# Mixture-of-experts stage in one run of 46 tiles, its router matmuls moved, and the first operand copies signalled by chunk

## The chip, the cores and the metric

One core of one Trainium2 chip (TensorE, VectorE, ScalarE, GpSimd and the DMA queues of SyncE and GpSimd). The metric is the time of one execution on the device in microseconds; lower is better. In the profile TensorE is PE, VectorE DVE, ScalarE ACT, GpSimd POOL and SyncE SP.

## The reference

Two sequences of 1024 tokens with 128 features pass two layers. Every sub-layer is added to its input and reads a layer-normalised copy of it:

```python
x = x + attention0(layernorm(x))   # 16 query heads of 8, one shared key and value head, softmax
x = x + experts(layernorm(x))      # router 128 -> 8, the best 2 of 8 experts, silu(g) * u, inner size 256
x = x + attention1(layernorm(x))   # 16 heads, scores (1 + s + s*s/2), causal, RMS per head, then Wo
x = x + dense(layernorm(x))        # 128 -> 384 -> 128, silu gate, integer weights
```

The router takes a softmax over 8 logits, keeps the two largest and scales them to the sum 1. A token's output is the sum of its two experts' outputs with these weights. A token goes through no other expert.

## The kernel before

Tokens lie in 16 tiles of 128, four tiles are a chunk, eight tiles (chunks 0 and 1, or 2 and 3) are a half. All engines run one written order each; semaphores alone tie them.

**First attention** (`first_attention`): 16 units (chunk by group of four heads). In `unit(u)` (L896) TensorE goes over eight key tiles `kt`; for each it issues four score matmuls (L840, bf16), parts of the maxima of a later unit (L817, reduced by VectorE at L1139), and the value matmuls of the tile before (L849, fp32, in two halves). ScalarE takes the exponentials (L1034). The last maxima are done early in unit 14 (`UNITS - 2`), so in the rest of unit 14 and in unit 15 TensorE has only scores and values. In this tail stand the next stage's first steps: after `kt` 4 of unit 14 the transposes of normalised chunks 0 and 1 (L937), after `kt` 5 the router's logits for both chunks (L940, `Router.tensor`, L229: eight fp32 matmuls of eight columns, each two instructions), after `kt` 7 the counts (`tensor_counts`, L239 to L244). VectorE picks each token's two experts in 13 small chained steps (`vector_first`, `vector_second`), then finds starts and slots (`vector_starts`, `vector_spots`, eight steps) and each slot tile's owner. GpSimd scatters the half's rows to a sorted array in HBM with 16 indirect DMAs (L377). Chunk 3 is normalised only after the last unit.

**Experts** (`experts`, L1375): each half has 23 slot tiles of 128 sorted rows, each tile owned by one expert. For tile n TensorE transposes it (`turn`, L1442), multiplies by the gate and up weights (`gate_up`, L1448), transposes the hidden product (`turn_hidden`, L1456) and multiplies by the down weights (`down`, L1464). ScalarE does silu (L1535) and a copy (L1541), VectorE the slot copy (L1573), the product (L1579) and the copy of the output (`leave`, L1586), SP the store to HBM (L1423). The steps of neighbouring tiles are interleaved. The two halves are separate loops: the second begins with two turns, when the first has drained, and its tiles must have been loaded by `loads(1)` (L1412), which SP issues after the store of tile `LOAD_AFTER` (21) and after a wait for the second half's scatter. In the first half's loop stand the second half's router steps, one after another between tiles 1 to 9 (chunk 3's transposes, its copy, logits of chunks 2 and 3, first, second, counts, starts, spots, owners). GpSimd scatters half 1, waits for the stores of half 0, and gathers half 0's results with 16 indirect DMAs (L390). VectorE adds them to x from tile 29 on (`ADDS`, L397), normalises chunks 0 and 1 in one go (tile 40), TensorE transposes them and projects the first operands of the second attention (`build`, L462; m = 0, 1 for queries and keys of chunk 0, m = 2, 3 for chunk 1). Three builds lie in the loop and the fourth behind it; then come four value matmuls.

**Operand copies**: SP copies each build's parts into an arena in pieces (`copy_group`, L487; six DMAs for each build and group of heads, L492). `first_copies` takes groups 0, 1, 2 in turn, for each m = 0 to 3; groups 0 and 1 have a semaphore each for all four builds, so that the second attention's pair 0 waits for 24 copies.

**Second attention** (L1641): pairs of heads g = 0 to 15, each with 12 items (scores L1767, square L1861, weights L1929 and L1934, sums L1785). Items 0 to 3 of a pair read chunk 0 alone. GpSimd squares each result (L1697 to L1703), between which stand the last gathers and the low parts of later builds (L484).

## Time and profile before

| what | us |
|---|---|
| median of 3 runs (908.24 to 913.17) | 909.84 |
| the profiled execution | 910.99 |
| its span, first to last instruction | 909.2 |

```profile
PE 830.1 (91%) x5578; PEld 315.3 (35%) x5578; DVE 664.0 (73%) x1120; ACT 581.6 (64%) x1031; POOL 297.8 (33%) x337
## 2 busy tenths in 40 slices
PE   5799999999999999979898398899889999999897
DVE  5999999989999995136366479778575379778543
PEclk8579999999999997569899799999899998999999
```

The first line is each engine's busy time, its share of the span and its instructions. Each digit below is one of 40 equal slices of the span (22.7 us): 9 is 90% busy or more; for PEclk it is the clock that TensorE was granted, in tenths of 2.4 GHz. Slices 16 to 22 hold the end of the first attention and the experts.

### The profile page before, as it was taken

To read this page: it belongs to the slowest core of one execution; us is meant where nothing else is said; L and a number is where in the kernel's file an instruction comes from. 1 tells how busy PE (TensorE), PEld (TensorE's weight loads), DVE (VectorE), ACT (ScalarE), POOL (GpSimd) and SP (SyncE) were. 2 spreads that over 40 slices of the span, in tenths; PEclk is the share of its full clock that TensorE was granted. 3 is DMA by queue.
4 is the path that set the end of the run, shared out by engine and by line. 5 is a ranking of instruction groups with operands and counts; after the bars stand their busy time and mean duration, and the time that the engine had idled before them with its cause. 6 is when DMAs were issued, how large, how long until landed. Compare 5 with 4: busy or idle time off the path is not lost.

```text
span 909.2 us, 15880 instructions
## 1 busy us (share of the span) xinstructions
PE 830.1 (91%) x5578; PEld 315.3 (35%) x5578; DVE 664.0 (73%) x1120; ACT 581.6 (64%) x1031; POOL 297.8 (33%) x337
## 2 busy tenths in 40 slices
PE   5799999999999999979898398899889999999897
PEld 2122222232222223136465132233223622322396
DVE  5999999989999995136366479778575379778543
ACT  4079999889999996533345266767565277577522
POOL 2023024403001105503360465545443056344400
PEclk8579999999999997569899799999899998999999
DMA  2301414001123000121421232200220012000001
GB/s 58 41 2 29 84 27 84 6 2 25 20 86 135 2 2 6 56 60 54 123 82 30 74 101 61 69 25 10 66 66 1 1 48 67 26 1 1 0 1 47
DMA packets 46845, 38.15 MB, mean 42 GB/s; under 512 B 8496, under 2 KB 45296, under 8 KB 46704
## 3 DMA queue, kind: packets, MB, share of 16 engines
q1 hardware_dynamic: 44216, 32.48, 13.7%
q0 software_dynamic: 2048, 4.20, 1.6%
q10 hardware_dynamic: 504, 0.46, 0.4%
q8 instruction: 46, 0.75, 0.4%
q14 instruction: 31, 0.25, 0.1%
HBM read 14.50 MB, written 9.18 MB: 26 GB/s over the span
## 4 chain that ended last, share of the span: by engine, by line
PE 30%; SPq 10%; issue 7%; POOL 4%; DVE 2%; ACT 2%; DMA 2%; ACTq 0%; DVEq 0%; POOLq 0%
SPq L492 10%; PE bank L1785 8%; PE pair L1767 5%; PE pair L1448 5%; PE bank L1464 2%; PE pair L2043 2%; PE bank L1806 2%; PE bank L534 1%; PE bank L1798 1%; PE bank L2057 1%; ACT probs L1861 1%; POOL y_parts L1701 1%; PE bank L1456 1%; POOL tokens L390 1%; DMA second_arena<-parts 1%
## 5 line engine op out<-in xcount | busy, mean ns | idle before, releaser
L1139 DVE TENSOR_REDUCE tops<-pair 128x1 f32<-128x1024 f32 x256 | 296.0, 1217 | 18.5 <-PE pair L817 15.6
L1034 ACT ACTIVATE probs<-bank 128x512 f32<-128x512 f32 x512 | 275.9, 596 | 47.4 <-PE bank L840 43.1
L1861 ACT ACTIVATE probs<-pair 128x1024 f32<-128x1024 f32 x192 | 151.8, 807 | 90.3 <-PE pair L1767 89.3
L849 PE MATMUL bank<-probs,v_op 128*32 128x256 f32 x2048 | 174.2, 414 | 4.8 <-ACT work L1047 4.8
L840 PE MATMUL bank<-first_arena,k_op 59*128 59x512 bf16 x480 | 156.5, 402 | 0.0
L817 PE MATMUL pair<-k_op,first_arena 56*128 56x512 bf16 x480 | 149.7, 394 | 4.7 <-DVE tops L1139 2.8
L1934 DVE TENSOR_SCALAR probs<-probs 128x1024 f32<-128x1024 f32 (+3 forms) x160 | 109.3, 691 | 26.9 <-ACT probs L1861 26.3
L1785 PE MATMUL bank<-probs,xnT 128*64 128x512 f32 (+3 forms) x512 | 122.4, 558 | 2.8 <-DVE probs L1934 2.7
L1929 DVE SCALAR_TENSOR_TENSOR probs<-probs,tri 128x256 f32<-128x256 f32 x128 | 79.5, 621 | 54.4 <-ACT probs L1861 53.4
L1697 POOL TENSOR_TENSOR square_sb<-work 128x512 f32<-128x512 f32 x32 | 38.0, 1189 | 153.4 <-ACT work L1870 153.2
L849 PEld LDWEIGHTS bank<-probs,v_op 128*32 128x32 f32 x2048 | 41.5, 111 | 118.5 <-ACT probs L1034 66.8
L1767 PE MATMUL pair<-first_arena 96*128 96x512 bf16 (+1 forms) x192 | 50.2, 347 | 17.3 <-DMA first_arena<-early 8.5
L1250 POOL TENSOR_TENSOR x<-x,work 128x128 f32<-128x128 f32 x14 | 6.4, 457 | 181.6 <-issue 99.0
L840 PEld LDWEIGHTS bank<-first_arena,k_op 59*128 59x128 bf16 x480 | 30.5, 95 | 100.4 <-ACT probs L1034 83.6
L1701 POOL TENSOR_SCALAR y_parts<-square_sb 128x512 fp32r<-128x512 f32 x32 | 51.8, 1618 | 6.3 <-PE bank L1798 3.9
L1767 PE MATMUL pair<-second_arena 96*128 96x512 bf16 (+1 forms) x192 | 48.9, 337 | 5.3 <-ACT probs L1861 4.0
L1448 PE MATMUL pair<-gate_up_sb,slot_x 128*128 x92 | 52.3, 652 | 1.4 <-DVE slot_x L1573 0.6
L1703 POOL TENSOR_TENSOR y_parts<-square_sb,y_parts 128x512 fp32r<-128x512 f32 x32 | 45.3, 1416 | 2.7
L1579 DVE TENSOR_TENSOR work<-work,pair 128x256 f32<-128x256 f32 x46 | 19.3, 419 | 36.2 <-ACT work L1535 36.0
L1535 ACT ACTIVATE work<-pair 128x256 f32<-128x256 f32 x46 | 17.7, 384 | 40.3 <-PE pair L1448 40.3
L1785 PE MATMUL bank<-probs,work 128*64 128x256 f32 (+2 forms) x192 | 41.8, 514 | 0.8 <-DVE probs L1934 0.7
L1785 PEld LDWEIGHTS bank<-probs,xnT 128*64 128x64 f32 x512 | 26.1, 138 | 41.1 <-issue 23.7
(225 smaller groups left out, 1037.6 us busy)
## 6 DMA issues: line engine op xcount, KB each, us to landing
first_arena<-parts SPq DMA_DIRECT2D x85, 64.0 KB, 2.6
second_arena<-parts SPq DMA_DIRECT2D x96, 32.0 KB, 2.0
second_arena<-parts SPq DMA_DIRECT2D x48, 64.0 KB, 2.6
sorted_y<-work SPq DMA_DIRECT2D x46, 64.0 KB
first_arena<-parts SPq DMA_DIRECT2D x72, 32.0 KB, 2.0
x<-x_in SPq DMA_DIRECT2D x4, 256.0 KB, 3.2
gate_up_sb<-gate_w SPq DMA_DIRECT2D x8, 128.0 KB, 4.3
gate_up_sb<-up_w SPq DMA_DIRECT2D x8, 128.0 KB, 4.2
```

What stands on the lines that cost most here:

```text
L492: queue.dma_start(self.arenas[half][DF * i:DF * (i + 1), which, first:last, CH * c:CH * (c + 1)], self.slot(m)[DF * first:DF * last, produ ...
L817: mm = nc.tensor.matmul(pair_banks[turn_of_maximum(n) % 2][:, half, :], query_rows(u, h, MROW)[:, P * t:P * (t + 1)], k_op[row_tile(h, MRO ...
L840: nc.tensor.matmul(ring_bank("score", n)[:, :], k_op[row_tile(h, KROWS), key:key + P], query_rows(u, h, KROWS), start=True, stop=True).the ...
L849: mm = nc.tensor.matmul(banks[2][32 * h:32 * h + 32, cols], v_op[:, tile, :], probs[:, 2 * (kt % 2) + h // 2, h % 2, cols], start=(kt == 0 ...
L1034: nc.scalar.activation(probs[:, 2 * (kt % 2) + h // 2, h % 2, :], bank[:, :], ACT.Exp, scale=SCALE0 / COPIES0).then_inc(s_exp, 1)
L1139: nc.vector.tensor_reduce(tops[:, u, t, h:h + 1], pair_banks[turn % 2][:, :, :], axis=AX.XY, op=ALU.max).then_inc(s_red, 1)
L1448: nc.tensor.matmul(gate_up_banks[n % 2], slot_x[:, n % 3, :], weights.gate_up[:, bass.DynSlice(owner, 1), :], start=True, stop=True).then_ ...
L1767: mm = nc.tensor.matmul(pair_banks[i % 2][:, h, q0:CH], op[:, 1, head, P * kt:P * (kt + 1)], op[:, 0, head, CH * c + q0:CH * (c + 1)], sta ...
L1785: mm = nc.tensor.matmul(banks[c][DV1 * h:DV1 * (h + 1), q0:CH], values.tiles[kt][:, column + DV1 * h:column + DV1 * (h + 1)], probs[:, i % ...
L1861: nc.scalar.activation(probs[:, i % 4, :, q0:CH], pair_banks[i % 2][:, :, q0:CH], ACT.Square, bias=1.0, scale=0.25).then_inc(s_square, 1)
L1929: mm = nc.vector.scalar_tensor_tensor(out=diagonal, in0=diagonal, scalar=1.0, in1=tri[:].unsqueeze(1).to_broadcast([P, 2, P]), op0=ALU.add ...
L1934: mm = nc.vector.tensor_scalar(tile[:, :, q0:CH], tile[:, :, q0:CH], 1.0, None, ALU.add)
```

## The change

Five edits. (1) In the tail of the first attention the logits of chunk 0 are issued within `kt` 5 and those of chunk 1 within `kt` 6 of unit 14, between the value matmuls' first half and the third score matmul; the counts go from the end of `kt` 7 into `kt` 0 of unit 15. (2) The second half's router: TensorE issues chunk 2's logits, chunk 3's transposes and chunk 3's logits ahead of the first tile; VectorE copies chunk 3, does the first two slot copies, and then all 13 picking steps ahead of the first product. Counts, starts and slots come at tile 1, owners at tile 3. (3) The two loops become one over 46 tiles, without the drain and the two turns between; `LOAD_AFTER` goes from 21 to 18. (4) Normalising and transposing chunks 0 and 1 is split over two tiles, and all four builds lie in the loop, one tile earlier; the router's gates for half 1 come after the four value copies. (5) The first operand copies of group 0 have one semaphore for builds 0 and 1 and one for 2 and 3, and group 1 a third. Pair 0 waits for the first at item 0 and for the second at item 4.

```diff
--- before.py
+++ after.py
@@ -433,7 +433,7 @@
         self.s_proj, self.s_hi, self.s_rest, self.s_mid, self.s_lo = (
...
+        self.s_group = [sem(f"s_b_group{n}") for n in range(3)]
         self.extra = None
...
@@ -449,11 +449,11 @@
...
-            for n in range(2):
+            for n in range(len(self.s_group)):
                 self.wait_group(engine, n)
 
     def wait_group(self, engine, n):
-        engine.wait_ge(self.s_group[n], OPERAND_COPIES * self.FIRST)
+        engine.wait_ge(self.s_group[n], OPERAND_COPIES * (self.FIRST if n == 2 else self.FIRST // 2))
 
     def tensor_project(self, pe, m, bank):
...
@@ -497,7 +497,7 @@
         for n in range(len(self.GROUPS)):
...
-                self.copy_group(queue, m, n, self.s_group[n] if n < 2 else self.s_copied[m])
+                self.copy_group(queue, m, n, (self.s_group[m // 2], self.s_group[2], self.s_copied[m])[n])
...
@@ -724,7 +724,7 @@
...
-    NEXT_TURN, NEXT_LOGITS, NEXT_COUNTS, NEXT_EXP = 4, 5, 7, 0
+    NEXT_TURN, NEXT_LOGITS, NEXT_COUNTS, NEXT_EXP = 4, {5: 0, 6: 1}, 0, 0
...
@@ -923,6 +923,10 @@
...
+                if u == UNITS - 2 and kt in NEXT_LOGITS:
+                    router.tensor(pe, 0, NEXT_LOGITS[kt], next_logits)
+                if last and kt == NEXT_COUNTS:
+                    router.tensor_counts(pe, 0, next_logits)
                 scores(u, kt, 2)
...
@@ -935,11 +939,6 @@
...
                         next_norm.tensor(pe, c, norm_banks)
-                if u == UNITS - 2 and kt == NEXT_LOGITS:
-                    for c in range(2):
-                        router.tensor(pe, 0, c, next_logits)
-                if u == UNITS - 2 and kt == NEXT_COUNTS:
-                    router.tensor_counts(pe, 0, next_logits)
...
@@ -1391,6 +1390,8 @@
...
+    route_bank = spare_banks[0]
...
@@ -1398,14 +1399,14 @@
...
-    LOAD_AFTER = 21
+    LOAD_AFTER = 18
     OWNERS = 4
 
-    TURN3, COPIED, LOGITS, FIRST, SECOND, COUNTS, STARTS, SPOTS = 1, 2, 3, 4, 5, 6, 7, 8
+    COUNTS, SPOTS, OWNED = 1, 1, 3
 
     ADDS = {6: 0, 7: 1, 8: 2, 9: 3, 11: 4, 12: 5, 14: 6, 15: 7}
-    STATISTICS, RSTD, NORMALISE, TURN, EXP = {10: 0, 15: 1}, 16, 17, 18, 16
-    BUILD = {20: 0, 21: 1, 22: 2}
+    STATISTICS, RSTD, NORMALISE, TURN = {10: 0, 15: 1}, 16, {17: 0, 18: 1}, {18: 0, 19: 1}
+    BUILD = {19: 0, 20: 1, 21: 2, 22: 3}
     BUILD_BANKS, VALUE_BANKS = (task_bank, spare_banks[0]), (spare_banks[1], down_bank)
 
...
@@ -1466,7 +1467,7 @@
...
         def build(m):
-            pe.wait_ge(next_norm.low, 2)
+            pe.wait_ge(next_norm.low, m // 2 + 1)
             pe.wait_ge(s_wparts, 3)
...
@@ -1487,42 +1488,35 @@
                 skip_runtime_bounds_check_because="an owner counts the true ones of seven comparisons")
             return list(values_of)
 
-        following = load_owners(0, 0)
-        for h in range(2):
-            base = S * h
-            owners = following
-            for s in range(2):
-                turn(base + s)
-            for s in range(S):
-                if s % OWNERS == OWNERS - 2 and len(owners) < S:
-                    owners += load_owners(h, len(owners))
-                if h == 0 and s == S - 1:
-                    following = load_owners(1, 0)
-                gate_up(base + s, owners[s])
-                if s >= 2:
-                    down(base + s - 2, owners[s - 2])
-                if s + 2 < S:
-                    turn(base + s + 2)
-                if s:
-                    turn_hidden(base + s - 1)
-                if h == 0:
-                    if s == TURN3:
-                        norm.tensor(pe, 3, spare_banks)
-                    if s == LOGITS:
-                        for c in (2, 3):
-                            router.tensor(pe, 1, c, task_bank)
-                    if s == COUNTS:
-                        router.tensor_counts(pe, 1, task_bank)
-                else:
-                    if s == TURN:
-                        for c in range(2):
-                            next_norm.tensor(pe, c, spare_banks)
-                    if s in BUILD:
-                        build(BUILD[s])
-            down(base + S - 2, owners[S - 2])
-            turn_hidden(base + S - 1)
-            down(base + S - 1, owners[S - 1])
-        build(3)
+        router.tensor(pe, 1, 2, route_bank)
+        norm.tensor(pe, 3, spare_banks)
+        router.tensor(pe, 1, 3, route_bank)
+        owners = load_owners(0, 0)
+        for n in range(2):
+            turn(n)
+        for n in range(2 * S):
+            h, s = divmod(n, S)
+            if s % OWNERS == OWNERS - 2 and len(owners) < S * (h + 1):
+                owners += load_owners(h, len(owners) - S * h)
+            if n == S - 1:
+                owners += load_owners(1, 0)
+            gate_up(n, owners[n])
+            if n == COUNTS:
+                router.tensor_counts(pe, 1, route_bank)
+            if n >= 2:
+                down(n - 2, owners[n - 2])
+            if n + 2 < 2 * S:
+                turn(n + 2)
+            if n:
+                turn_hidden(n - 1)
+            if h:
+                if s in TURN:
+                    next_norm.tensor(pe, TURN[s], spare_banks)
+                if s in BUILD:
+                    build(BUILD[s])
+        down(2 * S - 2, owners[2 * S - 2])
+        turn_hidden(2 * S - 1)
+        down(2 * S - 1, owners[2 * S - 1])
         pe.wait_ge(s_y, 2 * S)
         for n in range(4):
...
@@ -1541,28 +1535,25 @@
             nc.scalar.activation(hidden_t[:, n % 2, :], hidden_bank[:, 0:DFF0], ACT.Copy).then_inc(s_htcopy, 1)
 
         norm.scalar_rstd(act, 3)
-        for h in range(2):
-            base = S * h
-            for s in range(S):
-                silu_of(base + s)
-                if s:
-                    hidden_copy(base + s - 1)
-                if h:
-                    if s == RSTD:
-                        nc.scalar.preload_act_table_set(LN_EXP)
-                        next_norm.scalar_rstd_several(act, 0, 2)
-                        router.scalar_exp(act, 1)
-                    if s == TURN + 1:
-                        for c in range(2):
-                            next_norm.scalar_high(act, c, spare_banks[c], tokens)
-                    if s - 1 in BUILD:
-                        operands.scalar_high(act, BUILD[s - 1], BUILD_BANKS[BUILD[s - 1] % 2])
-                    if s - 2 in BUILD:
-                        operands.scalar_middle(act, BUILD[s - 2])
-            hidden_copy(base + S - 1)
-        for m in (2, 3):
-            operands.scalar_high(act, m, BUILD_BANKS[m % 2])
-            operands.scalar_middle(act, m - 1)
+        for n in range(2 * S):
+            h, s = divmod(n, S)
+            silu_of(n)
+            if n:
+                hidden_copy(n - 1)
+            if h:
+                if s == RSTD:
+                    nc.scalar.preload_act_table_set(LN_EXP)
+                    next_norm.scalar_rstd_several(act, 0, 2)
+                    router.scalar_exp(act, 1)
+                if s in TURN:
+                    next_norm.scalar_high(act, TURN[s], spare_banks[TURN[s]], tokens)
+                if s - 1 in BUILD:
+                    operands.scalar_high(act, BUILD[s - 1], BUILD_BANKS[BUILD[s - 1] % 2])
+                if s - 2 in BUILD:
+                    operands.scalar_middle(act, BUILD[s - 2])
+        hidden_copy(2 * S - 1)
+        operands.scalar_high(act, 3, BUILD_BANKS[1])
+        operands.scalar_middle(act, 2)
         operands.scalar_middle(act, 3)
...
@@ -1588,52 +1579,43 @@
         dve.wait_ge(s_results, UNITS)
         norm.statistics(dve, 3)
         norm.normalise(dve, 3)
-        for h in range(2):
-            base = S * h
-            for s in range(2):
-                slot_copy(base + s)
-            for s in range(S):
-                product(base + s)
-                if s >= 2:
-                    leave(base + s - 2)
-                if s + 2 < S:
-                    slot_copy(base + s + 2)
-                if h == 0:
-                    if s == COPIED:
-                        norm.vector_copy(dve, 3, spare_banks)
-                    if s == FIRST:
-                        router.vector_first(dve, 1, task_bank)
-                    if s == SECOND:
-                        router.vector_second(dve, 1)
-                    if s == STARTS:
-                        router.vector_starts(dve, 1, task_bank)
-                    if s == SPOTS:
-                        router.vector_spots(dve, 1, task_bank)
-                    if s == SPOTS + 1:
-                        router.vector_owners(dve, 1)
-                        router.vector_shift(dve, 1)
-                else:
-                    if s in ADDS:
-                        dispatch.vector_add(dve, 0, ADDS[s])
-                    if s in STATISTICS:
-                        next_norm.statistics(dve, STATISTICS[s])
-                    if s == NORMALISE:
-                        dve.wait_ge(dispatch.s_scatter, dispatch.scattered(0))
-                        for c in range(2):
-                            next_norm.normalise(dve, c)
-                    if s == TURN + 1:
-                        for c in range(2):
-                            next_norm.vector_low(dve, c, spare_banks[c], tokens)
-                    if s - 1 in BUILD:
-                        operands.vector_rest(dve, BUILD[s - 1], BUILD_BANKS[BUILD[s - 1] % 2])
-            leave(base + S - 2)
-            leave(base + S - 1)
-            if h:
-                for m in (2, 3):
-                    operands.vector_rest(dve, m, BUILD_BANKS[m % 2])
-                router.vector_gates(dve, 1)
+        norm.vector_copy(dve, 3, spare_banks)
+        for n in range(2):
+            slot_copy(n)
+        router.vector_first(dve, 1, route_bank)
+        router.vector_second(dve, 1)
+        for n in range(2 * S):
+            h, s = divmod(n, S)
+            product(n)
+            if n >= 2:
+                leave(n - 2)
+            if n + 2 < 2 * S:
+                slot_copy(n + 2)
+            if h == 0:
+                if s == SPOTS:
+                    router.vector_starts(dve, 1, route_bank)
+                    router.vector_spots(dve, 1, route_bank)
+                if s == OWNED:
+                    router.vector_owners(dve, 1)
+                    router.vector_shift(dve, 1)
+            else:
+                if s in ADDS:
+                    dispatch.vector_add(dve, 0, ADDS[s])
+                if s in STATISTICS:
+                    next_norm.statistics(dve, STATISTICS[s])
+                if s in NORMALISE:
+                    dve.wait_ge(dispatch.s_scatter, dispatch.scattered(0))
+                    next_norm.normalise(dve, NORMALISE[s])
+                if s in TURN:
+                    next_norm.vector_low(dve, TURN[s], spare_banks[TURN[s]], tokens)
+                if s - 1 in BUILD:
+                    operands.vector_rest(dve, BUILD[s - 1], BUILD_BANKS[BUILD[s - 1] % 2])
+        leave(2 * S - 2)
+        leave(2 * S - 1)
+        operands.vector_rest(dve, 3, BUILD_BANKS[1])
         for n in range(4):
             values.vector_copy(dve, n, VALUE_BANKS[n % 2])
+        router.vector_gates(dve, 1)
 
...
@@ -1808,15 +1790,17 @@
             mm.then_inc(s_o, 1)
 
         def pair(g):
-            if g < 2:
-                operands.wait_group(pe, g)
+            if g == 1:
+                operands.wait_group(pe, 2)
             elif g == 2:
                 for m in range(operands.FIRST):
                     operands.wait_copied(pe, m)
-            elif g % GROUP_PAIRS == 0:
+            elif g and g % GROUP_PAIRS == 0:
                 for m in range(g, g + 4):
                     operands.wait_copied(pe, m)
             for i in range(N):
+                if g == 0 and i in (0, LAST[0]):
+                    operands.wait_group(pe, i // LAST[0])
                 scores(g, i)
 
                 if i >= LAG:

```

## Rows read from the trace of the kernel before

**Rows 1.** Windows view, whole stretches: PE, PEld, DVE, ACT, POOL busy, clock, DMA, GB/s.
```profile
341.60:345.40 3.80, 3.80 (x40) 0.89 (x40) 2.36 (x2) 3.35 (x8) 1.31 (x6) 1.00 0.03 6
...
352.00:353.00 1.00, 1.00 (x13) 0.29 (x10) 0.86 (x5) 1.00 (x4) 0.92 (x2) 0.80 0.04 13
...
356.00:390.00 34.00, 34.00 (x187) 6.71 (x188) 7.91 (x37) 19.13 (x38) 15.63 (x16) 0.50 0.24 73
```

**Rows 2.** Timeline, TensorE: start, us, engine, line, op, shapes.
```profile
182.23 1.95 PE L802 MATMUL bank<-wv_sb,xnT 128*128 128x8 f32 x16
...
343.74 0.64 PE L849 MATMUL bank<-probs,v_op 128*32 128x256 f32 x8
...
344.84 0.64 PE L849 MATMUL bank<-probs,v_op 128*32 128x256 f32 x8
...
348.64 1.95 PE L229 MATMUL pair<-rw_sb,xnT 128*128 128x8 f32 x16
...
350.52 0.39 PE L883 MATMUL bank<-ident,neg_parts 128*12 128x128 bf16 x4
```

**Rows 3.** Windows view behind the block of L802, and at the seam.
```profile
185.40:188.70 3.30, 3.30 (x24) 0.53 (x20) 2.33 (x3) 2.26 (x5) 0.00 (x0) 0.50 0.02 5
188.80:192.20 3.40, 3.40 (x42) 1.24 (x40) 3.08 (x4) 2.85 (x7) 0.00 (x0) 1.00 0.00 0
...
448.20:451.50 3.30, 2.21 (x4) 1.10 (x5) 0.58 (x2) 0.00 (x0) 0.00 (x0) 0.50 1.03 289
```

**Rows 4.** Timeline: first and last of 13 picking steps, the first load.
```profile
350.63 0.22 DVE L275 TENSOR_TENSOR router_logit<-pair,rb_sb 128x64 f32<-128x64 f32 x1 [3.24 <-PE pair L229]
...
354.72 0.23 DVE L294 TENSOR_TENSOR router_chosen<-router_sel 128x64 bf16<-128x64 f32 x1
...
383.86 2.12 SPq L1416 DMA_DIRECT2D tokens<-sorted_x  x4
```

**Rows 5.** Timeline: entry into the experts.
```profile
397.93 1.12 DVE L106 TENSOR_SCALAR late_rows<-x,mv,rstd 128x128 f32<-128x128 f32 x4 [0.67 <-DVE mv L96]
...
399.63 1.95 PE L1448 MATMUL pair<-gate_up_sb,slot_x 128*128 x2
...
409.29 1.10 PE L1448 MATMUL pair<-gate_up_sb,slot_x 128*128 x2
...
416.17 1.10 PE L1448 MATMUL pair<-gate_up_sb,slot_x 128*128 x2
```

**Rows 6.** Timeline: tile 20, the seam, the first gather.
```profile
439.08 1.02 PE L1448 MATMUL pair<-gate_up_sb,slot_x 128*128 x2
...
440.71 1.02 PE L1448 MATMUL pair<-gate_up_sb,slot_x 128*128 x2
...
440.90 0.28 DVE L1586 COPY work<-bank 128x128 f32<-128x128 f32 x1
...
446.21 2.16 SPq L1416 DMA_DIRECT2D probs<-sorted_x  x4
...
448.81 0.48 PE L1442 MATMUL bank<-ident,probs 128*128 128x128 f32 x1 [1.84 <-DMA probs<-sorted_x]
...
455.09 0.99 POOL L390 DMA_INDIRECT tokens<-sorted_y,spot  x1 [13.56 <-DMA sorted_y<-work]
```

**Rows 7.** Timeline: the last gather, the add that needs it.
```profile
474.04 0.94 POOL L390 DMA_INDIRECT tokens<-sorted_y,spot  x1 [0.30 <-issue]
...
477.66 0.73 DVE L397 SCALAR_TENSOR_TENSOR x<-tokens,gates,x 128x128 f32<-128x128 f32 x2
```

**Rows 8.** Timeline: operand copies, pair 0, low part of build 4.
```profile
500.32 7.67 SPq L492 DMA_DIRECT2D first_arena<-parts  x12
...
517.69 1.23 PE L1767 MATMUL pair<-first_arena 96*128 96x512 bf16 x4 [8.51 <-DMA first_arena<-early]
...
548.27 1.21 POOL L484 TENSOR_TENSOR parts<-work,parts 128x512 bf16<-128x512 f32 x1
```

**Rows 9.** The chain that ended last, around 575 us: start, us, what.
```profile
572.89 2.41 DMA second_arena<-parts
```

More of the change, by code:

```diff
@@ L435, in __init__ @@
         self.s_copied = [sem(f"s_b_copied{m}") for m in range(BUILDS // 2)]
-        self.s_group = [sem(f"s_b_group{n}") for n in range(2)]
+        self.s_group = [sem(f"s_b_group{n}") for n in range(3)]
         self.extra = None
```

## The prediction

> **What bounds the kernel now.** I read the windows of the tail of the first attention first, then the timeline of the experts tile by tile, then the chain that ended last. Three things set the time between 340 and 575 us.
>
> First, TensorE's clock. In the tail of the first attention, with the maxima gone, it ran at 2.4 GHz as long as only scores and values (and the transposes) were issued; behind the logits and the four small transposes of the negated maxima it fell between 352 and 353 to 1.2 GHz and stayed there for all of 356 to 390 [rows 1, 2]. A half step (two scores, eight value instructions) took 1.10 us at the upper level (343.74 to 344.84) [rows 2]. At the lower one 34.00 us held 187 instructions, 20 of them counts and transposes by the code, so 16.7 half steps of ten of 2.0 us [rows 1].
>
> Second, a serial entry: chunk 3 is normalised until 399.05, and the first gate-up matmul starts at 399.63, at the lower clock (1.95 us for what takes 1.02 later) [rows 5, 6].
>
> Third, the seam between the halves: tile 20 starts at 439.08, one tile's pitch is 1.63 us, but the next half's first turn waits until 448.81 for a load issued at 446.21, and the first gather starts at 455.09 [rows 6]. Behind it GpSimd sets the pace: 16 gathers at 1.26 us, the last issued at 474.04; VectorE's add that needs it stands at 477.66 [rows 7]. From 500.32 SP's issue rate sets the pace (12 copies in 7.67 us, 0.64 each), up to the copy that lands at 575.30 and lets ScalarE go on [rows 8, 9]. What follows 575 depends on nothing earlier, so I sum up the shift of that point.
>
> **Tail logits apart, counts later.** The instructions are the same, 16 for the logits, now in two blocks of eight (1.95 / 2 = 1.0 us each), one half step before and one behind the negated transposes (0.39) [rows 2]. On the path this is worth nothing by itself. It is worth much if the clock stays up. The trace has no block of eight. It has a block of 16 of the same shape alone (L802, 1.95 us), and the clock fell behind it too, though the maxima were in the stretch then; with them it was back by 188.8 [rows 2, 3], without them it was not for 34 us and more [rows 1]. In the new order 1.0 + 0.4 + 1.0 us of thin work lie within 4.6 us, where 2.3 us lay together before. I take it that the clock still falls. Bounds: 0 and -15 us (first rival).
>
> The Trainium skill, page "TensorE: Matmul & The Clock Gate", section "A second HAM failure mode: psum-queue depth-cycling", says that short idles between groups of matmuls are enough to make the clock drop and return. It speaks against two thinner blocks saving the clock. By it the time is the forecast's; if it does not hold for blocks of this size, the first rival's.
>
> With the clock down the counts come two half steps later, some 3 us; the first scatter and its load (issued at 383.86 before) move to about 387, and are still hidden by the 399.05 [rows 4, 5]: 0. If the clock stays up they are no longer hidden; that is in the rival.
>
> **Entry.** From 399.05: last transpose and copy of chunk 3, 1.1; chunk 3's eight logit instructions at half speed, 1.3 (1.0 at full speed by rows 2); owner registers 0.2; two turns and slot copies, 1.6; 13 picking steps at 0.27, 3.5 (350.63 to 354.95 is 4.3 with GpSimd at work beside it, which is not so here; 4.3 is the upper end) [rows 4]; product 0.4; counts, a turn and a hidden turn before gate-up 2, 1.4. That makes gate-up 2 start at 408.5. TensorE idles about 2 us of these while VectorE picks, so tiles 2 and 3 still run at 1.2 GHz, 3.4 us each (double the 1.63): tile 4 starts at 415.3, where it started at 409.29: +6.0. Ends: +3 if the clock is up at once, +9 if two more tiles are slow.
>
> **Steps taken out of the tiles.** Tile 4 to tile 7 took 6.88 us where three pitches are 4.89 [rows 5, 6]: -2.0 for picking, counts, starts and slots. Starts, slots and owners come back at tiles 1 and 3 beside slow matmuls, counted above. Tile 20 so starts 4.0 later, at 443.1. The removed steps could be hidden wholly by slack: then only -1.
>
> **The seam.** No drain. But the load now comes behind the store of tile 18, whose copy out starts 1.8 us behind gate-up 20 (440.90 against 439.08); issue 0.7 later, landing 2.6 later (446.21 to 448.81) [rows 6]: 5.1 after gate-up 20. The turn of tile 23 would be wanted one pitch and 1.3 after gate-up 20, 2.9. So a wait of 2.2 us stays. Gate-up 24 comes 4 x 1.63 + 2.2 + 0.3 = 9.0 after gate-up 20 (13.0 before), the copy out of tile 22, which the gather needs, 1.8 behind that, its store issued and landed 2.7 later: the first gather 13.5 after gate-up 20. Before it was 16.0 [rows 6]: -2.5. The gather starts at 456.6, 1.5 later than before. Ends: 0 and -5 (store landing between 0.5 and 4). The scatter of half 1 begins about 411 and ends 21 us later plus landing, 434, before tile 18 is stored: it holds nothing.
>
> That wait of 2.2 us is an idle in a dense run. At the old seam TensorE idled 1.84 us after the drain [rows 6], and the clock stood at 0.50 behind it [rows 3]. I price it at an even chance of one slow tile, 1.63 / 2: +0.8; ends 0 and +6.5 (four slow tiles, the slower rival).
>
> **From the gather to the last store.** The last gather lands 22 us behind the first start, and before it held the add at 477.66 with only about 0.3 us to spare [rows 7]. In the new run VectorE reaches this add some 3 us too early, so the gather decides and what the seam gained for tiles 24 to 37 is not passed on: -0.2. Split normalising saves about 1 us at tile 42, but the first build, earlier by a tile, waits for VectorE's low part and takes it back; four builds in the loop cost what three and one behind did. -0.2, ends -2 and +1. The last store, right before SP's copies at 500.32 [rows 8], moves by +4.0 - 2.5 + 0.8 - 0.4 = +1.9.
>
> **Copies signalled by chunk.** SP's 72 first copies are not fewer. 12 copies let items 0 to 3 run from about 10 us behind SP's start (7.67 + 2.0) instead of 17.4 (517.69) [rows 8]; item 4 waits for 24 as before. Pair 0 is then some 3 us ahead, and with it its first result, the second gathers and the low part of build 4, which ended at 549.48 and released SP [rows 8]. SP itself is free at 500.32 + 47.1 (72 at 0.64 and its pauses) = 547.4. So the gain is cut at 549.5 - 547.4 = -2.1, and it passes the landing at 575.30 whole, as SP works without a gap there [rows 9]. If low part 4 is not early: 0; it cannot be over -2.1, as SP then decides. The gates' steps, now behind the value copies, lie in the wait for the copies: 0.
>
> **Sum.** 0 + 6.0 - 2.0 - 2.5 + 0.8 - 0.4 - 2.1 = -0.2 us. Against the profiled execution's 910.99 us (its span 909.2, and 1.8 around it that stays) that is 910.8; it lay 1.1 above the median of the runs, 909.84, so the forecast is 909.7, rounded to 909.5. Its own range, terms' ends taken singly, is 905.5 to 913.5.
>
> **Rivals.**
> (a) The clock stays at 2.4 GHz through the tail. For it: steps without logits kept it (341.6 to 345.4) [rows 1], and each block is half as long; against it: L802. 16.7 half steps at 1.10 instead of 2.0 save 15.0, less about 2 for ScalarE's extra work at unit 15, plus 2 for 352.6 to 356: -15.0. The first turn, at 401.6 by the entry's terms (399.05 + 1.1 + 1.3 + 0.2), would be ready at 386.6; the first load, issued a little before 383.86 and landed 2.6 later, about 386, takes nothing back. 909.5 - 15.0 = 894.5.
> (b) The clock survives the logits and falls at the counts and ScalarE's result copy in unit 15: five half steps at 1.10 instead of 2.0, -4.5, 905. For it: the counts are 16 thin matmuls more in one place; against it: (a)'s own against.
> (c) Slower: the wait at the turn of tile 23 lets the clock fall for four tiles at 3.26 instead of 1.63, +6.5 less the 0.8 counted: 915.2. It decides from a wait of some 2 us on. Against it: the old seam had a drain and the idle, this has a wait alone.
>
> **How the numbers follow.** Chances: forecast 0.45, (a) 0.29, (b) 0.13, (c) 0.13. One measurement can tell 0.5% (4.5 us) from no change. Faster by that: (a), most of (b), a tenth of the forecast: 0.43. Slower: (c) and a little of the forecast: 0.14. Within: 0.43. The range reaches from below (a) to (c): 892 to 915; the forecast's own is 905.5 to 913.5.
>
> **What would show it.** Clock 0.50 in the windows from 353 to 390; gate-up 4 at about 415 and gate-up 20 at about 443; a wait near 2 us for the load at the turn of tile 23; adds waiting for gathers at tiles 29 and 31; 72 copies by SP in one piece with the next 72, no gap. A clock of 1.00 at 360 to 370 and a first gate-up before 390 make the forecast wrong and (a) right.

## The result, and the profile after it

The changed kernel takes 888.16 us (median of four runs, 887.57 to 888.73), the kernel before 909.8: a ratio of 0.9757, 95% interval 0.9729 to 0.9786. That is 21.6 us faster, where I had said 0.3. The time lies outside my range of 892 to 915. The profiled execution took 888.58 us, its span is 886.8.

The page of the changed kernel: its span, TensorE's line, the granted clock in 40 slices, and the chain by engine.

```profile
span 886.8 us, 15886 instructions
PE 811.7 (92%) x5578; PEld 313.7 (35%) x5578; DVE 664.6 (75%) x1120; ACT 580.9 (66%) x1031; POOL 295.9 (33%) x337
PEclk9579999999999999989999689999999999999999
PE 24%; SPq 17%; issue 7%; POOL 3%; DMA 2%; DVE 2%; ACT 1%; DVEq 0%; POOLq 0%; ACTq 0%
```

The windows view of the changed kernel, columns as in [rows 1]. The first four windows are those of [rows 1, 3].

```profile
185.40:188.70 3.30, 3.30 (x40) 0.80 (x44) 3.27 (x3) 3.23 (x7) 0.00 (x0) 1.00 0.02 5
341.60:345.40 3.80, 3.80 (x40) 1.55 (x36) 1.69 (x3) 3.26 (x6) 1.85 (x5) 1.00 0.02 6
352.00:353.00 1.00, 1.00 (x18) 0.27 (x10) 1.00 (x1) 0.98 (x3) 0.95 (x1) 1.00 0.00 0
356.00:390.00 34.00, 28.55 (x237) 11.71 (x233) 16.98 (x73) 19.95 (x40) 15.63 (x16) 0.90 0.26 76
487.50:504.00 16.50, 10.68 (x31) 3.32 (x33) 4.30 (x10) 4.33 (x7) 3.90 (x5) 0.50 0.27 72
```

The clock did not fall in the tail. Before, 356 to 390 stood at 0.50, 1.2 GHz [rows 1]; here it is 1.00, 2.4 GHz, up to 381.4, and the 0.90 is the stretch from 381.4 to 388.3. The last row is where the clock now is low: TensorE waits for SP's copies there, and SP, not TensorE, sets the pace.

The timeline of the changed kernel in the tail: start, us, engine, line, operation. It answers to [rows 2, 4].

```profile
346.66 1.06 PE L229 MATMUL pair<-rw_sb,xnT 128*128 128x8 f32 x8
348.64 0.39 PE L883 MATMUL bank<-ident,neg_parts 128*12 128x128 bf16 x4
350.10 1.06 PE L229 MATMUL pair<-rw_sb,xnT 128*128 128x8 f32 x8
```

The three thin pieces (thin: matmuls of eight columns, or with twelve columns of weights) are those I forecast, 1.06, 0.39 and 1.06 us within 4.5 us. The clock stays up behind them.

The same view at the entry, at tiles 20 to 22, at the first gather and at SP's copies, against [rows 5 to 9].

```profile
379.88 1.11 DVE L106 TENSOR_SCALAR late_rows<-x,mv,rstd 128x128 f32<-128x128 f32 x4 [0.66 <-DVE mv L96]
382.26 1.85 PE L229 MATMUL pair<-rw_sb,xnT 128*128 128x8 f32 x8 [0.88 <-DVE xnT L141]
385.12 1.99 PE L1449 MATMUL pair<-gate_up_sb,slot_x 128*128 x2
388.66 0.22 DVE L294 TENSOR_TENSOR router_chosen<-router_sel 128x64 bf16<-128x64 f32 x1
389.03 0.19 PE L239 MATMUL pair<-router_chosen,before 128*128 128x64 bf16 x1 [0.32 <-DVE router_chosen L294]
390.20 1.12 PE L1449 MATMUL pair<-gate_up_sb,slot_x 128*128 x2
393.98 1.02 PE L1449 MATMUL pair<-gate_up_sb,slot_x 128*128 x2
421.93 1.02 PE L1449 MATMUL pair<-gate_up_sb,slot_x 128*128 x2
423.56 1.02 PE L1449 MATMUL pair<-gate_up_sb,slot_x 128*128 x2
424.42 2.15 SPq L1417 DMA_DIRECT2D probs<-sorted_x  x4
427.07 0.33 PE L1443 MATMUL bank<-ident,probs 128*128 128x128 f32 x1 [2.05 <-DMA probs<-sorted_x]
427.79 1.12 PE L1449 MATMUL pair<-gate_up_sb,slot_x 128*128 x2 [0.17 <-DVE slot_x L1564]
436.53 0.99 POOL L390 DMA_INDIRECT tokens<-sorted_y,spot  x1 [24.05 <-DMA sorted_y<-work]
447.92 0.74 DVE L397 SCALAR_TENSOR_TENSOR x<-tokens,gates,x 128x128 f32<-128x128 f32 x2 [2.02 <-DMA tokens<-sorted_y,spot]
480.66 7.66 SPq L492 DMA_DIRECT2D first_arena<-parts  x12
490.05 1.23 PE L1749 MATMUL pair<-first_arena 96*128 96x512 bf16 x4 [6.31 <-DMA first_arena<-parts]
524.69 1.20 POOL L484 TENSOR_TENSOR parts<-work,parts 128x512 bf16<-128x512 f32 x1
527.72 47.96 SPq L492 DMA_DIRECT2D second_arena<-parts  x72
```

The table sets these points beside those of before, with the two experiments that exchange the tail alone (below). All columns are profiled executions, in us from the start of the span.

| point | before | tail undone in the changed kernel | tail edit alone | changed |
|---|---|---|---|---|
| chunk 3 normalised | 399.05 | 399.50 | 380.75 | 380.99 |
| gate-up 4 | 409.29 | 412.77 | 393.63 | 393.98 |
| gate-up 20 | 439.08 | 440.72 | 423.52 | 421.93 |
| first gather | 455.09 | 455.81 | 439.23 | 436.53 |
| first copy of build 0 | 500.32 | 499.25 | 484.69 | 480.66 |
| first copy of build 4 | 549.50 | 546.23 | 535.33 | 527.72 |
| end of the span | 909.2 | 905.8 | 893.3 | 886.8 |

Of 22.4 us of span, 18.1 are there when chunk 3 is normalised, before any step that I had priced at anything but zero.

### The profile page after: what moved, and what is told of

Read it like the earlier page. It is cut to its first block, busy times and chain, and to the rows that moved or that the text cites. A ratio compares the mean times of both kernels' runs of the same rounds, so it can differ in the third digit from the quotient of the medians.

```text
span 886.8 us, 15886 instructions
## 1 busy us (share of the span) xinstructions
PE 811.7 (92%) x5578; PEld 313.7 (35%) x5578; DVE 664.6 (75%) x1120; ACT 580.9 (66%) x1031; POOL 295.9 (33%) x337
## 4 chain that ended last, share of the span: by engine, by line
PE 24%; SPq 17%; issue 7%; POOL 3%; DMA 2%; DVE 2%; ACT 1%; DVEq 0%; POOLq 0%; ACTq 0%
SPq L492 17%; PE bank L1767 7%; PE pair L1749 3%; PE pair L1449 3%; PE pair L2027 2%; PE bank L1788 2%; PE bank L1465 1%; PE bank L534 1%; PE bank L2041 1%; POOL tokens L390 1%; PE bank L1780 1%; DMA second_arena<-parts 1%; ACT probs L1845 1%; POOL y_parts L1683 1%; PE bank L1457 1%
## 5 line engine op out<-in xcount | busy, mean ns | idle before, releaser
L1138 DVE TENSOR_REDUCE tops<-pair 128x1 f32<-128x1024 f32 x256 | 295.8, 1217 | 17.4 <-PE pair L817 14.6
L849 PE MATMUL bank<-probs,v_op 128*32 128x256 f32 x2048 | 164.7, 394 | 5.1 <-ACT work L1046 5.1
L840 PE MATMUL bank<-first_arena,k_op 59*128 59x512 bf16 x480 | 148.1, 382 | 0.0
L1918 DVE TENSOR_SCALAR probs<-probs 128x1024 f32<-128x1024 f32 (+3 forms) x160 | 111.4, 704 | 30.1 <-ACT probs L1845 29.7
L1767 PE MATMUL bank<-probs,xnT 128*64 128x512 f32 (+3 forms) x512 | 124.4, 566 | 3.5 <-DVE probs L1918 3.5
L1913 DVE SCALAR_TENSOR_TENSOR probs<-probs,tri 128x256 f32<-128x256 f32 x128 | 76.0, 594 | 49.8 <-ACT probs L1845 48.8
L1449 PE MATMUL pair<-gate_up_sb,slot_x 128*128 x92 | 49.7, 623 | 1.9 <-DVE work L1570 0.7
L390 POOL DMA_INDIRECT tokens<-sorted_y,spot x32 | 31.4, 982 | 33.2 <-DMA sorted_y<-work 24.1
L1570 DVE TENSOR_TENSOR work<-work,pair 128x256 f32<-128x256 f32 x46 | 19.3, 419 | 30.0 <-ACT work L1529 29.8
```

The source lines that it names most:

```text
L840: nc.tensor.matmul(ring_bank("score", n)[:, :], k_op[row_tile(h, KROWS), key:key + P], query_rows(u, h, KROWS), start=True, stop=True).the ...
L849: mm = nc.tensor.matmul(banks[2][32 * h:32 * h + 32, cols], v_op[:, tile, :], probs[:, 2 * (kt % 2) + h // 2, h % 2, cols], start=(kt == 0 ...
L1138: nc.vector.tensor_reduce(tops[:, u, t, h:h + 1], pair_banks[turn % 2][:, :, :], axis=AX.XY, op=ALU.max).then_inc(s_red, 1)
L1449: nc.tensor.matmul(gate_up_banks[n % 2], slot_x[:, n % 3, :], weights.gate_up[:, bass.DynSlice(owner, 1), :], start=True, stop=True).then_ ...
L1767: mm = nc.tensor.matmul(banks[c][DV1 * h:DV1 * (h + 1), q0:CH], values.tiles[kt][:, column + DV1 * h:column + DV1 * (h + 1)], probs[:, i % ...
L1913: mm = nc.vector.scalar_tensor_tensor(out=diagonal, in0=diagonal, scalar=1.0, in1=tri[:].unsqueeze(1).to_broadcast([P, 2, P]), op0=ALU.add ...
```

## The experiments

One fact has to stand first, since every comparison needs it. **Executions of one kernel fall into two kinds.** The kernel before ran 38 times in all. 34 took 907.0 to 915.4 us (median 910.2), with a mean granted clock of at most 0.931 where it is listed. Four took 893.0, 894.4, 894.5 and 897.0 us, with 0.942 to 0.954. The second kind looks as if the clock had never fallen in the tail; none of these four was profiled, but every profiled execution below with such a mean clock has 1.00 there, and every one with 0.927 or less has 0.50. So the kind of an execution without a profile is inferred from its mean clock. I therefore count executions of each kind and compare medians within a kind. One execution of the kernel with the counts alone moved took 1232.2 us, with a mean clock of 0.554; it is left out, and its cause is not known.

**Tail edit alone, in the kernel before.**

```diff
-    NEXT_TURN, NEXT_LOGITS, NEXT_COUNTS, NEXT_EXP = 4, 5, 7, 0
+    NEXT_TURN, NEXT_LOGITS, NEXT_COUNTS, NEXT_EXP = 4, {5: 0, 6: 1}, 0, 0
...
+                if u == UNITS - 2 and kt in NEXT_LOGITS:
+                    router.tensor(pe, 0, NEXT_LOGITS[kt], next_logits)
+                if last and kt == NEXT_COUNTS:
+                    router.tensor_counts(pe, 0, next_logits)
                 scores(u, kt, 2)
```

> The kernel before with the tail edit alone: the eight logit matmuls of each chunk in the middle of key tiles 5 and 6 of unit 14, the counts in the middle of key tile 0 of unit 15. Theory (two thin blocks of 1.06 us do not bring TensorE's clock down, one of 1.95 us with the small transposes behind it did): chunk 3 is normalised 17 to 18 us earlier than in the kernel before, at about 381, and the time is 909.8 - 17.5 = 892.3, some 4 us above the changed kernel. Rival (the tail's edit is not what holds the clock; something in the rest of the change or the phase of a single execution does): clock 0.50 from 353 to 390 as before, 908 to 911.

Measured: 896.2 us (893.9 to 900.5), four of four with the clock kept, chunk 3 normalised at 380.75. Its windows row of the tail:

```profile
356.00:380.00 24.00, 19.56 (x180) 5.85 (x178) 11.18 (x51) 18.34 (x38) 15.63 (x16) 1.00 0.13 45
```

The theory held for the clock and for chunk 3; the time is 3.9 us above the 892.3 expected. It is 1.8 us above the four lucky executions of the kernel before (median 894.5), so that the clock is all that the edit is seen to bring.

**The tail of before, in the changed kernel** (the same lines taken back).

> The changed kernel with the tail of before: both chunks' logits together at the end of key tile 5, the counts at the end of key tile 7 of unit 14. Theory: the clock falls behind them as in the kernel before and the time comes to 888.2 + 17.2 to 20 (the entry then runs at the lower clock too, where my first forecast had it at +6.0 against the +2.75 of the changed kernel) = 905.5 to 909.5. Rival: 888.2, clock 1.00.

Measured: 908.1, 902.7 and 905.3 us with mean clocks of 0.925 to 0.928, and one of 888.1 with 0.951. Timeline rows, and the windows row of the tail, of its profiled execution (908.1):

```profile
347.79 1.95 PE L229 MATMUL pair<-rw_sb,xnT 128*128 128x8 f32 x16
349.67 0.39 PE L883 MATMUL bank<-ident,neg_parts 128*12 128x128 bf16 x4
412.77 1.02 PE L1450 MATMUL pair<-gate_up_sb,slot_x 128*128 x2
```

```profile
356.00:380.00 24.00, 24.00 (x136) 5.08 (x138) 7.67 (x37) 13.57 (x28) 14.66 (x15) 0.50 0.11 39
```

In 24 us TensorE gets 136 instructions through at 0.50 and is never idle; with the tail edit it gets 180 through, and has 4.4 us to spare. The three fallen executions have a median of 905.3, just below the 905.5 to 909.5 expected; the fourth, with the clock kept, takes what the changed kernel takes. This run is also my forecast's own case, the change with the clock down. I use it for that below.

**One half of the tail edit at a time, in the kernel before.** The logits apart with the counts left at key tile 7 (run twice), and the counts moved with the logits left together.

```diff
# logits alone
+    NEXT_TURN, NEXT_LOGITS, NEXT_COUNTS, NEXT_EXP = 4, {5: 0, 6: 1}, 7, 0
# counts alone
+    NEXT_TURN, NEXT_LOGITS, NEXT_COUNTS, NEXT_EXP = 4, 5, 0, 0
```

> The kernel before with the logits apart (one chunk in the middle of key tile 5, one of key tile 6) and the counts left at the end of key tile 7. Theory (it is the single block of 16 logit matmuls): 892.3, as with the whole tail edit. Rival 1 (it is the counts' place, some 3 us behind the logits): clock 0.50 as before, 909.8. Rival 2 (the clock survives the logits and falls at the counts, one and a half key tiles later): half level from about 356 on, 907 or so.

> The kernel before with the logits apart and the counts left at key tile 7 of unit 14, once more, for a profile of its usual execution. Eleven executions so far: one at 896.6 us with a mean clock of 0.949, ten at 905.5 to 912.1, most of these with 0.932 to 0.936, where the kernel before has 0.920 to 0.930. Theory (the apart logits no longer bring the clock down, the counts behind them do): in its usual execution the clock stays 1.00 past the second block and falls at the counts, some 5 us later than in the kernel before (352.6), at 357 to 360; 905 to 908. Rival (it falls at the logits as before and the difference lies elsewhere): half level from 350 to 353 on.

> The kernel before with the counts moved to the middle of key tile 0 of unit 15, and both chunks' logits left together at the end of key tile 5. Theory (the block of 16 logit matmuls brings the clock down by itself): clock 0.50 behind it as before, and the counts come later at the slow clock, 909.8 to 911. Rival (the clock falls for the logits but comes back, and only the counts behind them kept it down): half level for one short stretch of some 3.4 us, then 1.00: 909.8 - 15.5 = 894.

Counts alone: 909.0 to 915.3, nine of nine fallen. So the block of 16 logits does it without the counts at key tile 7 behind it. Logits alone: three of thirteen kept the clock (894.5, 896.6, 898.3), ten did not (905.5 to 912.1). The theory that the logits are the whole cause fell with this. Of the ten, seven have a mean clock of 0.932 to 0.936, above the 0.920 to 0.931 of the kernel before. A later fall, at the counts, would give that; both profiled executions happen to be of the kind that kept it, so where the others fall is not shown. For a clock kept in every execution both parts of the edit are needed, and it is open how the counts act.

**Dose, in the changed kernel.** Chunk 1's logits one half step behind chunk 0's, and each chunk's logits issued twice in their place.

```diff
# closer: chunk 1 at the end of key tile 5, not in the middle of 6
+                if u == UNITS - 2 and kt in NEXT_LOGITS:
+                    router.tensor(pe, 0, 1, next_logits)
# twice
-        for t in range(TPC * c, TPC * (c + 1)):
+        for t in [*range(TPC * c, TPC * (c + 1))] * times:
```

> The changed kernel with chunk 1's logits one half step behind chunk 0's instead of in the next key tile: 2 x 1.06 us of thin matmuls within about 3.3 us instead of 4.5, the counts at unit 15 as in the changed kernel. Theory (density of thin work in a stretch): some executions fall again, 904 to 906, clock 0.50 from about 353 on. Rival (two blocks are enough, however near): 888, clock 1.00.

> The changed kernel with each chunk's eight logit matmuls issued twice in their place, the second time over the same values: two blocks of 2.1 us instead of 1.06, still in two key tiles. Theory (the amount of thin work in one place decides, not that the chunks are apart): the clock falls behind one of them, and 888.2 + 2.1 + 16 = 904 to 908, clock 0.50 from about 353 on. Rival (being apart is enough, or the counts' place alone mattered): 888.2 + 2.1 = 890.3, clock 1.00.

Closer: 907.9 us with a mean clock of 0.926, and 889.95 with 0.952: one of each kind. Twice: 911.6 and 914.7, both fallen, above the 904 to 908 expected. The timeline of the closer one's profiled execution (907.9) with its windows row of the tail, and then those of the doubled one:

```profile
346.48 1.06 PE L229 MATMUL pair<-rw_sb,xnT 128*128 128x8 f32 x8
348.57 1.06 PE L229 MATMUL pair<-rw_sb,xnT 128*128 128x8 f32 x8
349.56 0.39 PE L883 MATMUL bank<-ident,neg_parts 128*12 128x128 bf16 x4
356.00:380.00 24.00, 24.00 (x135) 5.07 (x138) 7.71 (x37) 13.61 (x28) 13.05 (x14) 0.50 0.10 33
```

```profile
347.67 1.99 PE L229 MATMUL pair<-rw_sb,xnT 128*128 128x8 f32 x16
351.40 0.63 PE L883 MATMUL bank<-ident,neg_parts 128*12 128x128 bf16 x4
353.94 3.58 PE L229 MATMUL pair<-rw_sb,xnT 128*128 128x8 f32 x16
356.00:380.00 24.00, 24.00 (x134) 6.30 (x137) 9.48 (x45) 12.02 (x24) 8.55 (x9) 0.50 0.07 23
```

In the doubled one the four small transposes already take 0.63 us instead of 0.39, and the second block 3.58 instead of 1.99: one block of 1.99 us was enough. In the closer one the clock was down from 350.4. That fits the amount of eight-column work in one place as what counts, and not whether the chunks have a place each; both runs have only two executions.

| logits | counts | kept / all | us, kept | us, fallen |
|---|---|---|---|---|
| 16 together | key tile 7 | 4 / 38 | 893.0 to 897.0 | 907.0 to 915.4 |
| 16 together | unit 15 | 0 / 9 | | 909.0 to 915.3 |
| 16 together, changed kernel | key tile 7 | 1 / 4 | 888.1 | 902.7 to 908.1 |
| 16 and 16, changed kernel | unit 15 | 0 / 2 | | 911.6, 914.7 |
| 8 and 8, a half step apart, changed kernel | unit 15 | 1 / 2 | 890.0 | 907.9 |
| 8 and 8, a key tile apart | key tile 7 | 3 / 13 | 894.5 to 898.3 | 905.5 to 912.1 |
| 8 and 8, a key tile apart, four kernels | unit 15 | 28 / 28 | 883.8 to 900.5 | none |

The four kernels of the last line are the changed one, the tail edit alone, and the two experiments below, first copies as before and load queued earlier. Seven of the 28 executions were profiled, and all seven have 1.00 in the tail; the others count by their mean clock, 0.942 to 0.955.

**The changed kernel again**, twice, for the share of executions that keep the clock.

> The changed kernel again, unchanged, beside the kernel before. The executions so far fall in two groups by TensorE's clock in the tail: the kernel before was at 907 to 915 us with a mean clock of 0.920 to 0.930 in 17 of 19 executions, and at 894.5 and 897.0 with 0.947 and 0.952 in two. Theory (the fall depends on where an execution's clock decisions land on the thin block, and two apart blocks leave none of them low enough): all executions of the changed kernel near 888, none over 892. Rival (it is a matter of luck in both kernels, only with other odds): one or more of them near 904 with a mean clock under 0.935.

> The changed kernel a third time, for the share of executions that keep the clock and to compare the next kernel with. Theory: all of them keep it (12 of 12 over the three calls), 887 to 891; the kernel before keeps it in about one of ten. Rival (luck in both kernels): at least one near 904.

Measured: 890.2 us (887.3 to 891.5) and 888.2 (888.1 to 889.0); with the first four, 12 of 12 kept, median 888.5.

**First copies signalled as before**, in the changed kernel, run twice.

```diff
-                self.copy_group(queue, m, n, (self.s_group[m // 2], self.s_group[2], self.s_copied[m])[n])
+                self.copy_group(queue, m, n, self.s_group[n] if n < 2 else self.s_copied[m])
...
-            if g == 1:
-                operands.wait_group(pe, 2)
+            if g < 2:
+                operands.wait_group(pe, g)
```

> The changed kernel with the first copies signalled as in the kernel before: pair 0 waits for all 24 copies of its heads' group, pair 1 for the other 24. Theory: pair 0 starts 7.6 us later, its first result, the gathers behind it and the low part of build 4 with it, and SP, free 47.1 us after its first copy, waits for that part: 2.1 us by my forecast, 3.8 by the gap of the run with the tail edit alone (531.6 to 535.3). So 888.2 + 2.1 to 3.8 = 890.3 to 892.0. Rival (something else releases build 4, or the loss is taken back before the end): within 0.5 us of 888.2.

> The changed kernel with the first copies signalled by heads' group as before, again beside the changed kernel. In the first run SP's first copy of build 4 came 48.96 us behind its first copy of build 0, in the changed kernel 46.86 to 47.06, but the medians were 890.5 and 890.2. Theory (the 2.0 us reach the end): 1 to 2.5 us over the changed kernel. Rival (they are taken back by the waits behind 575 us): within 0.5 us of it.

Measured: 890.5 beside the changed kernel's 890.2, and 891.6 beside its 888.2. Two timeline rows of the first:

```profile
498.69 1.23 PE L1749 MATMUL pair<-first_arena 96*128 96x512 bf16 x4 [14.21 <-DMA first_arena<-early]
530.37 10.13 SPq L492 DMA_DIRECT2D second_arena<-parts  x16
```

Pair 0 waits 14.21 us instead of 6.31, and SP's first copy of build 4 comes 48.96 us behind its first of build 0 (530.37 - 481.41); in the second run 49.73. In the three profiled executions of the changed kernel it is 47.06, 46.86 and 47.42. So the edit is worth 1.9 to 2.3 us at this point, the low end of the theory. At the end the two runs differ, 0.3 and 3.4 us; all eight executions against the eight beside them make 2.6 us (891.3 and 888.7). From build 4 to the end of the span takes 356.8 and 359.4 us in these two, and 357.0 and 356.6 in the changed kernels beside them: code that is the same varies there by more than the edit is worth. That it reaches the end is likely, and not shown to better than a few us.

**The load of the second half queued two tiles earlier**, in the changed kernel.

```diff
-    LOAD_AFTER = 18
+    LOAD_AFTER = 16
```

> The changed kernel with the second half's load queued behind the store of tile 16 instead of 18. In the changed kernel tile 22 starts 4.23 us behind tile 21 because the turn of tile 23 waits for this load, issued at 424.42; it would be issued at about 420.3 and land before the turn. Theory (the wait is on the path: tile 22's store starts the gathers, and the last gathers the end of the stage): first gather 2.4 us earlier (434.1), the last store and all behind it 1.5 to 2.4 us earlier, 885.8 to 886.7. Rival (GpSimd's gathers and VectorE's work behind them absorb it, or a fuller stretch moves a fall of the clock): 888.2 within 0.5.

Measured: 885.0 us (883.8 to 885.4), where the changed kernel beside it took 890.2 (887.3 to 891.5); 885.8 to 886.7 was expected. It is the fastest of all, below both kernels. Its timeline:

```profile
422.76 1.02 PE L1449 MATMUL pair<-gate_up_sb,slot_x 128*128 x2
424.40 1.02 PE L1449 MATMUL pair<-gate_up_sb,slot_x 128*128 x2
426.15 1.12 PE L1449 MATMUL pair<-gate_up_sb,slot_x 128*128 x2
434.79 0.99 POOL L390 DMA_INDIRECT tokens<-sorted_y,spot  x1 [21.46 <-DMA sorted_y<-work]
478.36 7.66 SPq L492 DMA_DIRECT2D first_arena<-parts  x12
```

Tile 22 follows tile 21 by 1.75 us instead of 4.23. The first gather comes 12.0 us behind gate-up 20 instead of 14.6, and the first copy 43.6 behind the gather (44.1): the 2.5 us of the wait were on the path, as the theory said. The medians differ by 5.1 us, or by 3.4 from the 888.5 of all twelve executions of the changed kernel; the trace accounts for 3.1 (first copy of build 0, 55.6 us behind gate-up 20 against 58.7).

## Why the prediction was wrong, step by step

**The clock in the tail: the step that failed.** "I take it that the clock still falls." I had one comparison, the block of 16 at L802 [rows 2, 3], and took its fall to hold for two blocks of half its length. The trace had no such block, as I wrote, and the bounds of 0 and -15 us stood beside the term; but I took the end at 0 as the likeliest and gave the other 0.29. The runs show that the difference from L802 decides: one block of 1.99 us brought the clock down, two of 1.06 us a half step apart did so in one execution of two, a key tile apart with the counts out of the way in none of 28. L802 was moreover a comparison that held for one execution: in half of the profiles the clock does not fall behind it (last section). With this, rival (a) came true in its mechanism; its time, 894.5, was 6.3 us too high, most of it from the tail itself (3.1) and the entry (3.3). Rival (b), a fall at the counts, did not come in any of the 28.

**The rule that I leaned on.** The Trainium skill, page "TensorE: Matmul & The Clock Gate", section "A second HAM failure mode: psum-queue depth-cycling", has short idles between groups of matmuls as what makes the clock swing. I took it to speak against the thinner blocks, which does not follow: it is about idles, and the blocks leave none in the profile. Nor do the runs agree with it here. With the tail edit TensorE was busy 19.56 of 24.00 us and kept 2.4 GHz; without it, busy 24.00 of 24.00, it had 1.2 GHz. What stood before the fall was a run of eight-column matmuls, in which the profile counts the engine as busy all the time.

**The size of (a): -15.0 forecast, -18.1 measured** up to chunk 3's normalising. From the transposes of chunks 0 and 1 it was 53.6 us before (345.41 to 399.05) and is 36.45 now (344.54 to 380.99): 17.2. I had counted the half steps from 356 to 390 and left out the last transposes and value matmuls behind them, which also ran at half speed: 2.99 us before (390.58 to 393.57) and 1.66 now (373.86 to 375.52). That is 1.3 of the 2.2 us; the rest I can put only on the two corrections of about 2 us that I let cancel; no run splits them. Behind these matmuls nothing changed, 5.5 us to chunk 3 in both. Another 0.9 is luck: in this execution the clock did not fall behind L802. The transposes start at 344.3 to 344.6 in the profiles where it did not, whatever the kernel, and at 345.2 to 345.6 where it did.

**Entry: +6.0 forecast, +2.75 measured** (10.2 us from chunk 3 to gate-up 4 before, 13.0 now), and +3.0 in the run with the clock down. The chain up to gate-up 2 was right: 9.45 us forecast, 9.2 measured, the 13 picking steps in 3.3. The mistake is tiles 2 and 3, which I ran at 1.2 GHz because I had TensorE idle for about 2 us while VectorE picks. Gate-ups 0 and 1, at half speed, filled that time (385.12 to 388.71): TensorE idled 0.32 us, and the clock was back at 388.3. This was the lower end that I had named.

**Steps out of the tiles: -2.0 forecast, -1.84 measured** (gate-up 4 to 20: 29.79 and 27.95). Right.

**Seam: -2.5 and +0.8 forecast, -1.4 measured.** The wait at the turn of tile 23 was forecast at 2.2 us; its row has 2.05, and it holds tile 22 up by about 2.5 (4.23 less the 1.63 pitch and 0.1). The first gather comes 14.6 us behind gate-up 20; I had said 13.5 and, with the slow tile, 14.3. In this profile the clock did not fall behind the wait. It did in three of the eight profiles that have the wait (tail undone, logits twice, and one of the changed kernel), for 3.4 us each; rival (c), four slow tiles, was not seen. I took the wait as given where one constant removes it.

**Pace and end stage: -0.4 forecast, -1.1 measured.** VectorE's adds wait for gathers three times, 3.3 us together, as forecast, but the gathers are not the whole path: the last comes at 455.32, and from it to the first copy it is 25.3 us where it was 26.3 (474.04 to 500.32).

**Copies: -2.1 forecast, -2.1 measured** (49.18 and 47.06 us from build 0's first copy to build 4's). Pair 0 starts 9.4 us behind SP's first copy, forecast about 10; the low part of build 4 ends at 525.9, before SP is free at 527.7.

**The sum.** -18.1, +2.75, -1.8, -1.4, -1.1 and -2.1 make -21.8 at build 4's first copy; 0.6 more comes behind it. With the tail undone the same terms make +0.45, +3.0, -1.8, -0.9, -1.8 and -2.2, -3.3 in all, and a span 3.4 us shorter, where I had -0.2. So my sum for the clock-down case was 3 us too high, which is the size of the entry's miss. The profiled execution, 908.1, lies inside the range that I gave that case; the median of its three, 905.3, just below it. By kind: the rest of the change is worth 6.0 us where the clock is kept (894.5 to 888.5) and 4.9 where it fell (910.2 to 905.3), and the tail edit 15.7 by moving every execution to the kind with the clock kept. By the run of the tail edit alone (896.2) the split is 14.0 and 7.7, so it is known to some 2 us.

## What to carry to other kernels

Where a term is "does the clock fall here", one block that fell is a point, not a rule: ask how far the new case lies from it and whether it falls in every execution. If one side is worth more than all your other terms together, the rest of the sum cannot save the forecast, and this is the question to look at longest. Thin matmuls (eight columns wide here) can be handed out a few at a time between larger ones at no cost that shows (888.1 us with the tail undone and the clock kept, 888.5 with it), and an engine that counts as 100% busy with them can still lose half its clock. Count executions by their mean clock before comparing medians: 34 to 4 here, in a kernel whose runs had looked like one group.

## What the runs showed of the hardware

**Whether a thin block brings the clock down depends on the execution, and in part one can read it off the trace.** The block L802 is the same 16 matmuls in every kernel here, at 182 us. In 14 profiles the clock fell behind it in seven and not in the other seven. The first fall of the clock in the span, at the start of the first attention, came at 17.4, 17.9, 17.9, 18.1, 18.3, 18.4 and 18.6 us in the seven, and at 18.9, 19.1, 19.3, 19.6, 19.6, 19.7 and 19.8 in the others. The windows view of the kernel with the early load (first fall 17.9), then that of the changed kernel's second run (18.9):

```profile
185.40:188.50 3.10, 3.10 (x24) 0.53 (x20) 2.09 (x3) 2.03 (x5) 0.00 (x0) 0.50 0.02 5
```

```profile
185.40:188.50 3.10, 3.10 (x40) 0.81 (x36) 3.10 (x3) 3.04 (x7) 0.00 (x0) 1.00 0.02 5
```

So the two falls, some 167 us apart, hang together: it looks as if the execution sets where in the kernel the clock can change. This fits the Trainium skill, page "TensorE: Matmul & The Clock Gate", section "What's actually happening": the watch on activity "doesn't reset when your kernel starts". The trace agrees. I had read the fall behind L802 as a property of the block; the changed kernel's own profile, first fall at 19.6, has none. The tail is more robust than that: with the blocks a key tile apart it kept the clock in nine profiles, with first falls from 17.4 to 19.7, and with the 16 together it fell in profiles with 18.1, 19.6 and 19.8. What sets the four lucky executions of the kernel before apart is open.
